# Expert layers with weight columns stationary and blocks of tokens streamed, in an attention and expert kernel

**Trace summary.** How to read it: one execution, slowest core, us unless ns; L and a number is a source line. 1 busy time by engine, 2 the same in 40 slices (tenths; PEclk the granted TensorE clock), 3 DMA queues, 4 the chain that set the end, 5 groups by cost and what they waited for, 6 DMA issues and landing times.

```text
span 7221.5 us, 209590 instructions
## 1 busy us (share of the span) xinstructions
PE 6402.2 (89%) x59278; PEld 3721.7 (52%) x60277; DVE 6347.6 (88%) x12042; ACT 5893.4 (82%) x10343; POOL 5421.0 (75%) x5955
## 2 busy tenths in 40 slices
PE   4776799999999999999989999999899999983999
PEld 3665355555554555555545554555455555542776
DVE  3999899999999999999999999999999999993111
ACT  2222599999999999999999999999999999992222
POOL 0554598989998999889989998999899989980000
PEclk9888799999999999999999999999999999995999
DMA  2999666566556556655565566556655665552000
GB/s 75 252 264 246 149 117 120 114 133 116 116 116 132 117 117 114 133 118 116 113 130 117 117 114 134 116 116 113 130 118 119 112 135 116 116 115 58 3 3 3
DMA packets 2774704, 859.89 MB, mean 119 GB/s; under 512 B 2631094, under 2 KB 2750502, under 8 KB 2774310
## 3 DMA queue, kind: packets, MB, share of 16 engines
q1 hardware_dynamic: 2774438, 856.68, 58.2%
HBM read 125.66 MB, written 79.54 MB: 28 GB/s over the span
## 4 chain that ended last, share of the span: by engine, by line
ACT 35%; PE 22%; issue 18%; DVE 9%; ACTq 2%; SPq 1%; POOL 1%; DMA 1%; DVEq 0%; POOLq 0%; another core or an unknown queue 0%
ACT R L944 34%; DVE MX L1149 8%; PE PS L707 6%; PE PS L717 5%; PE PS L812 4%; PE PS L828 3%; PE PS L726 2%; ACT OA L926 1%; ACTq L943 1%; SPq L455 1%; PE PS L820 1%; POOL RB L570 1%; DMA VS<-v_values 0%; ACTq L926 0%; PE PS L791 0%
## 5 line engine op out<-in xcount | busy, mean ns | idle before, releaser
L1149 DVE TENSOR_REDUCE MX<-PS 128x1 f32<-128x482 f32 (+1 forms) x9653 | 5546.2, 646 | 129.2 <-PE PS L707 128.7
L944 ACT ACTIVATE R<-PS,BS 128x1024 uint8<-128x1024 f32 (+1 forms) x4600 | 5395.3, 1197 | 155.7 <-PE PS L717 143.6
L570 POOL TENSOR_SCALAR RB<-X 128x1024 bf16<-128x1024 uint8 x4600 | 4752.3, 1049 | 612.5 <-PE PS L726 372.2
L707 PE MATMUL PS<-arena,QP 128*128 128x482 bf16 (+1 forms) x9653 | 3505.8, 370 | 152.8 <-DVE MX L1149 75.3
L717 PE MATMUL PS<-arena,QP 128*128 128x512 bf16 (+1 forms) x8201 | 2512.5, 378 | 123.9 <-issue 98.5
L726 PEld LDWEIGHTS PS<-VB,RB 128*128 128x128 bf16 x36800 | 1578.6, 96 | 1061.8 <-ACT OA L926 244.4
L726 PE MATMUL PS<-VB,RB 128*128 128x32 bf16 x36800 | 1635.4, 177 | 204.4 <-ACT OA L926 165.2
L707 PEld LDWEIGHTS PS<-arena,QP 128*128 (+1 forms) x9653 | 914.7, 96 | 1041.8 <-DVE MX L1149 613.5
L717 PEld LDWEIGHTS PS<-arena,QP 128*128 (+1 forms) x9200 | 661.3, 97 | 794.9 <-ACT R L944 563.7
L944 ACT ACTIVATION_READ_ACCUMULATOR R<-PS,BS 128x1 f32 x4600 | 979.8, 213 | 0.0
L1265 DVE SCALAR_TENSOR_TENSOR VS<-PS,VS 128x176 f32<-128x176 f32 x234 | 93.8, 401 | 418.1 <-ACT VS L972 418.1
(11 more groups left out here) (115 smaller groups left out, 2309.9 us busy)
## 6 DMA issues: line engine op xcount, KB each, us to landing
k_parts<-arena SPq DMA_DIRECT2D x45, 1024.0 KB, 5.4
X<-R SPq DMA_TRANSPOSE x2300, 3.0
VS<-v_values SPq DMA_DIRECT2D x45, 576.0 KB, 5.9
arena<-k_parts SPq DMA_DIRECT2D x44, 526.0 KB, 3.9
arena<-k_parts SPq DMA_DIRECT2D x40, 578.5 KB, 4.1
arena<-in_ctx SPq DMA_DIRECT2D x45, 512.0 KB, 6.2
v_values<-arena SPq DMA_DIRECT2D x45, 512.0 KB, 6.9
QP<-q_parts SPq DMA_DIRECT2D x9, 800.0 KB, 5.3
```

Of the source, the lines that this page charges most:

```text
L570: pool.tensor_scalar(RB[h][:, :].rearrange("w (b j q) -> w b j q", b=4, j=2), TT[s][:, at:at + CH // 2].bitcast(U8).rearrange("w (b q j) - ...
L707: nc.tensor.matmul(bank(4 + i % 3)[:, 0:n], QP[:, bass.ds(qb, P)], KT[:, side * NK + at:side * NK + at + n], start=True, stop=True).then_i ...
L944: nc.scalar.activation(R[k % RING][:, at:at + w], bank(2 * slot, 2)[:, 0:w], ACT.Exp, bias=BS[:, u, 0:1], scale=BS[:, u, 1:2], accum_out=Z ...
L1149: nc.vector.tensor_reduce(MX[:, par * DA + d:par * DA + d + 1], ap, axis=A_AXIS, op=ALU.max).then_inc(a_used, 1)
```

**Starting point.**

| | before |
|---|---|
| time, median of 3 runs | 7215.86 us (7215.35 to 7224.93) |
| time of the profiled execution | 7223.36 us |
| its span | 7221.5 us |
| its granted TensorE clock, mean | 0.968 |
| TensorE busy | 6402.2 us (89%) |
| VectorE busy | 6347.6 us (88%) |
| ScalarE busy | 5893.4 us (82%) |
| GpSimd busy | 5421.0 us (75%) |

**Reference program.**

```python
x = x + attention(layernorm(x), ctx) @ Wp + bp      # the projection by Wp and what follows
h = layernorm(x)                                     # 1600 x 256, float32
scores = softmax(h @ gate_w.T)                       # 16 experts
topk_w, topk_idx = top_k(scores, 2)
combine = sum(one_hot(topk_idx, 16) * topk_w[..., None], axis=1)
gu = einsum('th,ehj->etj', h, w_gate_up)             # inner width 176, gate and up
y = einsum('eti,eih,te->th', silu(gu[..., :176]) * gu[..., 176:], w_down, combine)
gu_s = h @ shared_gate_up                            # inner width 352
y = y + (silu(gu_s[..., :352]) * gu_s[..., 352:]) @ shared_down
x = x + y
```

**Modification.** The experts' inner width is taken as one axis of 18 x 176 = 3168 and cut into 25 groups of 128 columns (the last has 96), 3 shared groups first and then 22 routed ones. A group's weight columns are the stationary operand; the normed, turned activations of a block of tokens are streamed: four blocks, three of 384 tokens and one of 448. The result has hidden units on partitions, so it is the streamed operand of the down matmuls as it is, and the inner transposes are gone; the output comes out turned and is turned back once per block and tile. The routing weights now lie along the free axis: they are turned, stored to DRAM and read back, broadcast to the partitions of each group, into a ring of 14 buffers in the place of VB, and are applied by a multiplication of their own. Projection, norm and routing are done block by block, in slots between the 25 groups of the block before; those of block 0 stand alone at the start, the turning back and adding of a block lie in slots of the next. The loops become straight code. The weights' layout in SBUF has gate and up apart, and their loads write runs of 176 elements where the old ones wrote 352. Attention is unchanged.

```diff
--- before.py
+++ after.py
...
-    NX = E + 2
+    GROUPS = -(-(E + 2) * I // P)
+    SHARED = E * I // P
+    ROUTED = list(range(SHARED))
+    ORDER = list(range(SHARED, GROUPS)) + ROUTED
+    FFN = [[0, 1, 2], [3, 4, 5], [6, 7, 8], [9, 10, 11, 12]]
+    HIDDEN = (E + 2) * I
+    CB_RING = 14
+    assert E * I % P == 0 and [t for ts in FFN for t in ts] == list(range(NT))
...
+        CW = [VB[:, :].bitcast(F32)[:, i * 448:(i + 1) * 448] for i in range(CB_RING)]
...
+        def tokens(B):
+            return FFN[B][0] * P, min(len(FFN[B]) * P, NQ - FFN[B][0] * P)
+        def rows_of(t):
+            return min(P, NQ - t * P)
+        def turn_number(B, i, second):
+            return 2 + 2 * FFN[B][0] + (len(FFN[B]) if second else 0) + i
+        def norm_t(B, c):
+            n = len(FFN[B]) * P
+            return OA[:, FFN[B][0]:FFN[B][0] + len(FFN[B]), :].rearrange("p t d -> p (t d)")[:, c * n:(c + 1) * n]
+        def wide(g):
+            return min(P, HIDDEN - g * P)
+        def spans(r):
+            cuts = sorted({r * P, (r + 1) * P} | {e * I for e in range(E) if r * P < e * I < (r + 1) * P})
+            return [(a // I, a - r * P, b - r * P) for a, b in zip(cuts, cuts[1:])]
+        def loaded(n):
+            return sum(16 * len(spans(k % SHARED)) for k in range(n % CB_RING, n + 1, CB_RING))
+        def ffn_slots(group, prepare, finish):
+            for B in range(-1, len(FFN) + 1):
+                for j in range(GROUPS):
+                    if 0 <= B < len(FFN):
+                        group(B, j)
+                    if B + 1 < len(FFN):
+                        prepare(B + 1, j)
+                    if B >= 1 and (j == 0 or 0 <= j - 13 < len(FFN[B - 1])):
+                        finish(B - 1, j)
         def width(c):
             return CH if c < NC - 1 else TAIL
...
+            wg = WG.rearrange("p (c g n) -> p c g n", c=2, g=2)
+            wd = WD.rearrange("p (g n) -> p g n", g=GROUPS)
+            for c in range(2):
+                sp.dma_start(wg[:, c, :, E * I:HIDDEN],
+                             s_gu[c * P:(c + 1) * P, :].rearrange("p (g n) -> p g n", g=2)).then_inc(ws_in, 16)
+            sp.dma_start(wd[:, SHARED:GROUPS - 1, :],
+                         s_dn[0:(GROUPS - 1 - SHARED) * P, :].rearrange("(g p) n -> p g n", p=P)).then_inc(ws_in, 16)
+            sp.dma_start(wd[0:wide(GROUPS - 1), GROUPS - 1, :], s_dn[(GROUPS - 1 - SHARED) * P:2 * I, :]).then_inc(ws_in, 16)
+            for e in range(E):
+                for c in range(2):
+                    sp.dma_start(wg[:, c, :, e * I:(e + 1) * I],
+                                 w_gu[e, c * P:(c + 1) * P, :].rearrange("p (g n) -> p g n", g=2)).then_inc(w_in, 16)
+                if e % 4 == 0:
+                    at = e // 4 * 6
+                    n = min(6, SHARED - at)
+                    sp.dma_start(wd[:, at:at + n, :],
+                                 w_dn.rearrange("e i d -> (e i) d")[at * P:(at + n) * P, :].rearrange("(g p) d -> p g d", p=P)).then_inc(w_in, 16)
+            def store_tiles(B):
+                for t in FFN[B]:
+                    sp.wait_ge(yo_ok, t + 1)
+                    sp.dma_start(of[t * P:t * P + rows_of(t), :], X[0:rows_of(t), t, :]).then_inc(y_out, 16)
+            for B in range(len(FFN)):
+                at, n = tokens(B)
+                sp.wait_ge(cbs_ok, B + 1)
+                sp.dma_start(Cd[:, at:at + n], CBT[0:E, 0:n]).then_inc(cd_out, 16)
+                sp.wait_ge(cd_out, 16 * B + 16)
+                for r in ROUTED:
+                    k = B * SHARED + r
+                    if k >= CB_RING:
+                        sp.wait_ge(cw_used, k - CB_RING + 1)
+                    for e, lo, hi in spans(r):
+                        sp.dma_start(CW[k % CB_RING][lo:hi, 0:n], Cd[e, at:at + n].partition_broadcast(hi - lo)).then_inc(cw_in[k % CB_RING], 16)
+                if B >= 1:
+                    store_tiles(B - 1)
+            store_tiles(len(FFN) - 1)
             sp.wait_ge(y_out, NT * 16)
...
+            def turn_tile(n, finished):
+                pe.wait_ge(fa_ok, n - 1)
+                pe.wait_ge(ftc_ok, n - 1)
+                wait_above_zero(pe, yo_ok, finished)
                 for c in range(2):
-                    last = nc.tensor.transpose(bank(0)[:, c * P:c * P + P], FA[:, c * P:c * P + P], identf[:, :])
...
+            def project_out(B, i):
+                t = FFN[B][i]
+                pe.wait_ge(ftc_ok, turn_number(B, i, False))
+                wait_above_zero(pe, x2_ok, t)
+                wait_above_zero(pe, cbs_ok, B)
                 for c in range(2):
-                    last = nc.tensor.matmul(bank(1)[:, 0:D], FT[:, c * P:c * P + P], WPS[:, c * D:c * D + D],
+                    last = nc.tensor.matmul(bank(7)[:, 0:D], FT[:, c * P:c * P + P], WPS[:, c * D:c * D + D],
                                             start=c == 0, stop=c == 1)
                 last.then_inc(fm_ok, 1)
-            with pe.Fori(0, NT) as t:
-                pe.wait_ge(fa_ok, t + (NT + 1))
+            def logits(B, i):
+                pe.wait_ge(ftc_ok, turn_number(B, i, True))
+                wait_above_zero(pe, lm_ok, B)
+                wait_above_zero(pe, cbs_ok, B)
                 for c in range(2):
...
+                    last = nc.tensor.matmul(bank(7)[:, D + i * E:D + i * E + E], norm_t(B, c)[:, i * P:i * P + P],
+                                            GWT[:, c * E:c * E + E], start=c == 0, stop=c == 1)
+                last.then_inc(lg_ok, 1)
...
+            def turn_routes(B, i):
+                t = FFN[B][i]
+                pe.wait_ge(cb_ok, t + 1)
+                nc.tensor.transpose(bank(7)[0:E, i * P:i * P + P], CB[:, t * E:t * E + E], identf[:, :]).then_inc(cbt_ok, 1)
+            def prepare(B, j):
+                k = len(FFN[B])
+                if 0 <= j - 2 < k:
+                    turn_tile(turn_number(B, j - 2, False), FFN[B - 2][0] if B >= 2 else 0)
+                if 0 <= j - 3 < k:
+                    project_out(B, j - 3)
+                if 0 <= j - 8 < k:
+                    turn_tile(turn_number(B, j - 8, True), FFN[B - 2][0] if B >= 2 else 0)
+                if 0 <= j - 9 < k:
+                    logits(B, j - 9)
+                if 0 <= j - 17 < k:
+                    turn_routes(B, j - 17)
+            def up(B, j):
+                q, g, n = B * GROUPS + j, ORDER[j], tokens(B)[1]
+                if B == 0 and j == 0:
+                    pe.wait_ge(ws_in, 64)
+                if B == 0 and j == GROUPS - SHARED:
+                    pe.wait_ge(w_in, (2 * E + 4) * 16)
+                if j == 0:
+                    pe.wait_ge(ftc_ok, turn_number(B, len(FFN[B]) - 1, True))
+                if q >= 2:
+                    pe.wait_ge(hn_ok, q - 1)
+                for side in range(2):
+                    for c in range(2):
+                        at = (c * 2 + side) * HIDDEN + g * P
+                        last = nc.tensor.matmul(bank(side * 2 + q % 2)[0:wide(g), 0:n], WG[:, at:at + wide(g)],
+                                                norm_t(B, c)[:, 0:n], start=c == 0, stop=c == 1)
+                last.then_inc(gu_ok, 1)
+            def down(B, j):
+                q, g, n = B * GROUPS + j, ORDER[j], tokens(B)[1]
+                pe.wait_ge(hn_ok, q + 1)
+                if j == 0 and B > 0:
+                    pe.wait_ge(yt_ok, 2 * B)
                 for c in range(2):
...
+                    last = nc.tensor.matmul(bank(4 + c)[:, 0:n], WD[0:wide(g), g * D + c * P:g * D + c * P + P],
+                                            HN[q % 2][0:wide(g), 0:n], start=j == 0, stop=j == GROUPS - 1)
+                last.then_inc(dn_ok, 1)
+            def group(B, j):
+                up(B, j)
+                if j > 0:
+                    down(B, j - 1)
+                elif B > 0:
+                    down(B - 1, GROUPS - 1)
+            def finish(B, j):
+                if B == len(FFN) - 1 and j == 0:
+                    down(B, GROUPS - 1)
+                if j == 0:
+                    return
+                i = j - 13
+                t = FFN[B][i]
...
+                pe.wait_ge(ftc_ok, turn_number(min(B + 2, len(FFN) - 1), len(FFN[min(B + 2, len(FFN) - 1)]) - 1, True))
+                wait_above_zero(pe, yo_ok, t)
                 for c in range(2):
...
+            ffn_slots(group, prepare, finish)
...
+            def copy_normed(B, i):
+                act.wait_ge(ft_ok, turn_number(B, i, True))
+                k = len(FFN[B])
+                nt = OA[:, FFN[B][0]:FFN[B][0] + k, :].rearrange("p t d -> p (t d)").rearrange("p (c n) -> p c n", c=2)
+                nc.scalar.activation(nt[:, :, i * P:i * P + P], bank(6)[:, 0:D].rearrange("p (c n) -> p c n", c=2),
+                                     ACT.Copy).then_inc(ftc_ok, 1)
+            def prepare(B, j):
+                k, t0 = len(FFN[B]), FFN[B][0]
+                if 0 <= j - 2 < k:
+                    copy_heads(B, j - 2)
```

(231 more changed lines are left out.)

42 lines of the change are left out of this document (5 added, 37 removed).

**After the run.** The edit saved 3.6% of the run time.

The changed kernel takes 6962.6 us (median of 4, 6951.25 to 6965.37), the kernel before 7215.6 us. The ratio is 0.9644, 95% interval 0.9633 to 0.9656: 253 us less. The profiled execution took 6961.68 us with a span of 6959.9 us, against 7221.5 us, so the spans differ by 261.6 us.

A forecast was written before the change was run, and what follows sets the result against it. TensorE was taken to bound the expert steps. Attention's end 6503 + exposed preparation 40 + weights' wait 10 + expert stage 440 + tail 8 = 7001, plus 2 between span and time: 7003 us, range 6962 to 7058.

The forecast's parts named there:

- The matmuls: In the expert stage: 25 groups of six matmuls over 1600 tokens, 240,000 columns instead of 285,000, 406 us.
- the exposed preparation of the first block: Before the groups: three tiles stay exposed, 3/13 of 83 us plus 3 x 6.68, about 40 us.
- the wait for the weights: At the routed groups: load at 253 GB/s until about 6542, pieces half as long, may wait some 10 us.
- the allowance for uncovered chains: In the expert stage: uncovered chains or table switches add perhaps 10 us.
- Hiding: Projection, turning and routing of the last ten tiles move in between the groups; the old phases cost 164 us.
- TensorE's work in the slots: Between the groups: the last ten tiles' preparation takes an estimated 2 us of TensorE each, 20 us.
- TensorE mostly idle in the old preparation: In the old projection, statistics and routing after 6503 us: TensorE at half clock and mostly idle.
- Inner turns: In the expert steps: the new work has no inner transposes; no separate saving given, old up plus turns 1.41 us.
- The tail: At the end of the kernel: turns, adds and stores of four tiles take 8 us.
- The way to the other side: Route-weight broadcasts: some 37 per block, 5 us each without overlap, four blocks 740 us, kernel 7300; slower 0.03.
- the experts' stage: The groups with slot work, output turns and uncovered chains or table switches: about 440 us, against 554 before.

**Why the prediction had the mechanism right and its sum too high.**

The forecast was 7003 us, range 6962 to 7058, faster with 0.96; measured were 6962.6 us (ratio 0.9644, 0.9633 to 0.9656). Direction and mechanism held; the gain was 253 us instead of 213, which lies at the very edge of the range. The matmuls were priced right, to 3 us of 406. The step that failed is the price of everything around them: the exposed preparation of the first block, taken from the old price per tile (40 us put down, 28.3 measured), the wait for the weights, from the old speed of their load (10 us put down, none in the changed kernel), and the allowance for uncovered chains (10 us put down, none seen). All three were too large.

**The main cause.** The change gains in two nearly equal parts, in a stage where nothing but TensorE's queue and a serial preparation set the time. (1) Projection, norm and routing stood alone for 165.3 us and now for 28.3: 137 us, of which 82.5 are hiding and 54.5 a cheaper preparation. (2) The stretch from the first expert matmul to the end fell from 553.2 to 434.5 us, 119 us, although it now carries 18 us of the next blocks' preparation.

**Part 1, preparation.** The prediction took 40 us for the three tiles of block 0, by scaling the old price per tile (3/13 of 83 us plus 3 x 6.68). Hiding was right: with all blocks prepared ahead of the groups the kernel took 7027.8 us, 64 us more than the change; there the preparation stood alone for 110.8 us, 82.5 more, and the groups got 19.9 us shorter. 17.6 of these are TensorE's work in the slots, for which the prediction put down 20. What failed is the scaling. Taken block by block, thirteen tiles take 110.8 us, 8.5 each, not the 12.7 of the old loops: turns, copies and matmuls of neighbouring tiles overlap, and the softmax is taken once per block. By the two chains of waits, projection and statistics went from 80.9 to 54.8 us and norm and routing from 84.3 to 56.0, so both passes gained, nearly alike. ScalarE's loads of function tables (1.28 us each) are no part of it, though the old routing has 13 and the new preparation 8: the old ones run while VectorE picks the experts, ScalarE then waits another 3 us for the next turn, and neither chain passes through one. How much is owed to overlap and how much to fewer and straight instructions was not tried. Cost of the slip: 40 - 28.3 = 12 us.

**The wait for weights** was put at 10 us by keeping the old 253 GB/s and halving the pieces. In the changed kernel the load ran at 304 to 348 GB/s (stretches of 5 us; 233 to 283 before) and was over by about 6530 us, 33 us after the row with which the preparation starts; the first group that needs routed weights came at 6538.7, so no wait shows. The faster load came with a change that the prediction did not weigh: the down weights are now written to 128 partitions instead of 88. With groups of 88, which puts them back on 88 partitions and leaves the number of transfers and the length of the gate and up pieces as they are, the same load ran at 210 to 240 GB/s, took 47 us, and TensorE stood 1.0 us for it. In the changed kernel 47 us would have meant a wait of an estimated 6 us (6497.2 + 47 against 6538.7). The shorter pieces are not cleared by this: on 88 partitions the kernel before, with pieces of 1408 bytes instead of 704, was the faster one, though its order and number of transfers differ as well. And the margin is small: with blocks of 256 tokens the first routed group came earlier and TensorE stood 2.6 us. The prediction also called TensorE mostly idle in the old preparation. While the weights load it is busy for 10.22 of 20 us, at half clock; only later does it idle for more than two thirds (37.5 us busy of the 123 from 6545 us on).

**Part 2, the matmuls.** The prediction priced a streamed column at 1.69 ns and counted 240,000 of them instead of 285,000, 406 us. Measured: 1.68 ns, 403 us. That the price is per column, and not per multiplication or per instruction, is shown from two sides. With groups of 88 hidden columns instead of 128 the same arithmetic took 7138 us, 176 us more, where 105,600 more columns x 1.68 ns make 177. With blocks of 256 instead of 384 tokens, and so half as many matmuls again for the same columns, a group cost 1.69 ns a column and the kernel 6964.7 us, no change. So what the rewrite's matmuls save is not the longer stream but the columns. Down streamed 234 x 512 = 119,800 with 88 of 128 rows in use and now streams 80,000, 67 us: 59 by filling the 128 rows, 8 because the last tile of 64 tokens no longer costs as much as a full one. Up streamed 164,700 and now 160,000, 8 us: the last tile gives 11, the padding of the last group takes 3 back. The Trainium skill, TensorE: Matmul & The Clock Gate, section Why this matters for your kernels, has a matmul of 32 contraction rows take the same time as one of 128; no run here has 32 rows, but the one with 88 (485 ns against 486 for 128, at 384 columns) agrees. The Trainium skill, FP8 and Floating Point Precision, section TensorE Precision Notes, gives true float32 as four passes; with one column a clock and pass at 2.4 GHz that makes an estimated 640 ns for 384 columns, and the 645 ns between matmuls of the trace (1.29 us for two) agree.

**Inner turns.** They were paid in full: with one of the two left out the kernel before took 26 us less (interval 16 to 36), as 234 x 0.11 us would have it. Both are 51 us by the trace (234 x 0.22). The prediction subtracted them only tacitly, by pricing the new stage afresh.

**Boundaries of tiles** were not named in the prediction. Each old tile ended with a chain through ScalarE (the last silu) and VectorE (the last multiplication, then the adding to X) that nothing covered: 553.2/13 = 42.6 us a tile against 18 x 2.27 = 40.9, some 22 us in all (the first matmuls at half clock and the end of the kernel are in it). One such end of a tile in the kernel before, where L828 is down and L1277 the adding to X:

```profile
6709.21 1.74 PE PS L828 x8
...
6710.98 0.43 DVE VS L1277
```

The groups run across block boundaries without one. Together: -67 - 8 - 51 - 22, plus 18 for the slots (1.76 us of turns, projection and logits for each of ten tiles), 3 for the output turns, 7 for the tail and 3 for the first groups at half clock: about -117 of the -119. Columns and turns are shown by runs; the 22 us of the boundaries are read from the trace alone.

**Uncovered chains** were allowed 10 us and cost nothing: TensorE is busy for 200.00 of the 200 us from 6700 to 6900, and a group's silu and two multiplications (0.49 + 0.56 + 0.55 us) fit under the next up matmuls (2.58 us). The tail was right: 7.4 us for 8. The way to the other side, broadcasts of 5 us each that follow one another, did not come: a broadcast lands 3.4 us after its issue (median; 1.6 to 5.5), but they overlap, and the DMA engines are busy for a fifth of the time.

**Attention** ended 5.8 us earlier (6497.17 instead of 6502.99). Its code is unchanged, and in the six profiles the step that marks its end (the memset of X on GpSimd) lies between 6481.5 and 6493.2 us, with the kernels of both kinds mixed, so this is scatter and not an effect. So 6 of the 41 us by which the sum was off are chance.

In sum, by the profiled spans: 12 for the preparation, 10 for the weights, 13 in the experts' stage (440 against 427 up to the tail; the 10 for uncovered chains are in it), 1 for the tail and 6 of scatter are, up to rounding, the 41 us between the 7001 that the terms add up to and the span of 6959.9.

**What to carry to other kernels.**

Where a float32 matmul stage is bound by TensorE, count streamed columns, and raise the rows that each of them uses: packing 176-wide experts into groups of 128 took 59 us off the down matmuls here, a stream longer than 256 columns nothing. Before costing a batched version of a serial phase, don't scale the serial price per tile: 12.7 us became 8.5 when tiles were taken in blocks and nothing yet was hidden, and all but the first block then went into the slots at 1.8 us a tile. When a load must finish before a stage starts, count the partitions that it writes as well as its bytes: 128 instead of 88 for the down weights cut it from 47 us to 33. In a queue that is shown to have no idle time, allow nothing for chains that are shorter than the work queued behind them.

**What the runs showed of the hardware.**

- A turn of 128 float32 columns costs TensorE 0.11 us, 0.86 ns a column, about half of a float32 matmul's 1.68 ns a column (both at full clock).
- The granted clock stayed at 0.50 through all 110 us of preparation in the run with all preparation ahead of the groups, though TensorE was busy for about half of that time (stretches of that run; the third number from the end is the clock), and rose within the first groups:

```profile
6520.00:6540.00 20.00, 11.56 (x36) 8.07 (x36) 9.04 (x31) 5.32 (x10) 0.00 (x0) 0.50 0.16 46
6580.00:6600.00 20.00, 9.35 (x34) 6.61 (x32) 10.38 (x42) 6.23 (x10) 0.00 (x0) 0.50 0.00 1
6620.00:6640.00 20.00, 20.00 (x63) 11.78 (x62) 5.57 (x10) 2.79 (x6) 0.00 (x0) 1.00 0.23 53
```

- A float32 weight load of 128 x 128 takes 190 ns and stays hidden under streams of 256 columns (430 ns), also when every matmul has new weights.
- The same 9.7 MB of weights moved at 304 to 349 GB/s where the down weights were written to 128 partitions (three kernels) and at 210 to 240 GB/s where, of the load, only that was changed, to 88 partitions; the kernel before, also with 88 but with runs twice as long and more transfers, had 233 to 283 (5 us stretches in the load's body).
